# The first softmax's exponentials straight out of PSUM: one ScalarE instruction per head, with the negated maximum as bias and the sum accumulated

## The chip, the cores and the metric

The kernel runs on all 8 cores of one Trainium2 chip; each core works alone on its own 512 tokens and no data passes between cores. The time of a run is that of the slowest core, in microseconds (us) on the device. Five engines run side by side, each through its own queue in order: TensorE (PE; its weight loads are PEld), VectorE (DVE), ScalarE (ACT), GpSimd (POOL) and SyncE (SP, which issues the DMAs). An instruction that waits for a semaphore holds up everything behind it in its engine's queue.

## The reference, cut to what matters

Two layers stand one behind the other. The first is a cross attention with 16 heads over 77 keys, a residual and a layer norm; the second a Mamba2 block (input projection, short convolution, state space scan, gate, output projection) and another cross attention.

```python
def _L0_xattn_ref(query, key, value, mask, Wq, bq, Wk, bk, Wv, bv, Wo, bo, gamma, beta):
    ...
    scores = jnp.einsum('bqhd,bkhd->bhqk', q, k) / np.sqrt(D_HEAD).astype(np.float32)
    scores = jnp.where(mask[:, None, :, :], -jnp.inf, scores)
    probs = jax.nn.softmax(scores, axis=-1)
    out = jnp.einsum('bhqk,bkhd->bqhd', probs, v).reshape(B, Lq, HEADS * D_HEAD)
    out = out @ Wo + bo
    x = query + out
    ...
```

```python
        h = _mamba2_block(x, ...)
        return _cross_attention(h, encoder_out, encoder_padding_mask, ...)
```

The softmax of `scores` over 77 keys, 16 heads a token, is the "first softmax" here. The second attention's softmax (8 heads) is left as it is.

## The kernel before

A core takes 8 tiles of 128 tokens: tiles 0 to 3 are the first 512 tokens of the sequence, of which only the running state is wanted, tiles 4 to 7 are its own (for the cores of a first half, the state is set to zero in between). After a prologue that joins the weights, a software pipeline runs: in iteration i each engine calls its list of steps, each for tile i minus a lag, in an order written out by hand (`steps` in each engine's block, run by `run_steps`). Lag 0 is the first attention's scores and softmax, lag 1 its product, residual and norm (`attend0`, `y0_add` to `y0_norm`), lag 2 the input projection and the convolution (`hn_norm`, `turn_hn`, `hn_move`, `project_bc`, `project_dt`, `project_in`, `conv_in_bc`, `conv_in_x`, `dt_in`, `dt_first`, `conv_x_first`, `conv_x_rest`), lags 3 and 4 scan, gate and output, lag 5 the second attention. Iterations 0 to 7 have a first softmax; iteration 8 and the four behind it (with `last_steps`) have none.

The first softmax of a tile t: TensorE writes the scores of 6, 6 and 4 heads into the PSUM banks ps0, ps1, ps2 (`scores0`). For each of the three groups VectorE takes the maximum of each head (L758) and subtracts it on the way to SBUF tile sc0 (L764); ScalarE takes one exponential over the whole group in SBUF (L562). VectorE then sums all 16 heads in one instruction (`s0_sums`, L870), zeroes the sums of rows that are masked whole (L872), takes the reciprocal (L874), and GpSimd multiplies (`s0_norm`, L521). In the next iteration TensorE turns the result (`turn_probs0`), ScalarE moves it (`p0_move`, L568), and TensorE multiplies it by the joined values (`attend0`).

On VectorE `s0_sums` stands between `dt_in` (L887, L889) and `dt_first` (L899 to L909), so it holds up the dt chain and the convolution (L934) behind it, which end with `y0_add` (L792); the norm that starts there leads to the next iteration's `hn_norm` (L843), `turn_hn` (L1147) and `hn_move` (L663).

Of the kernel before, what the change touches and what calls it, by code (L numbers as in the profile page):

```python
# [21 lines left out]
P = 128  # L22
# [137 lines left out]
def build(nc, a, out):  # L160
    ctx = ExitStack()
    with ctx:
# [46 lines left out]
        mx0, sm0 = sb("mx0", [P, H0]), sb("sm0", [P, H0])  # L209
# [39 lines left out]
        dt_ps = ps[2][:, 256:256 + HM]  # L249
# [19 lines left out]
        s0_sub = [sem(f"s0_sub{g}") for g in range(3)]  # L269
        s0_exp, s0_sum, s0_fix, s0_rec, s0_prob = (sem(n) for n in ("s0_exp", "s0_sum", "s0_fix", "s0_rec", "s0_prob"))  # L270
# [120 lines left out]
        def _(pool):  # L391
# [160 lines left out]
        def _(act):  # L552
# [158 lines left out]
            for part in range(3):  # L711
# [29 lines left out]
            s0_exps_rest(1)  # L741
            run_steps(SECOND, [s for s in steps[early:] if s[0] not in (s0_exps_rest, p0_move)], whole_only, carried_only)
# [8 lines left out]
        def _(dve):  # L751
            def shifted(groups, gs, sc, mx, ready, mxs, sub, turned, value, read):
# [92 lines left out]
            def s0_shift(gs, t):  # L845
                shifted(G0, gs, sc0[:, t % 2, :], mx0, s0_ready, s0_max, s0_sub, p0_turned, t + 1, max(t - 1, 0))

            def s0_shift_first(t):
                s0_shift((0,), t)

            def s0_shift_rest(t):
                s0_shift((1, 2), t)
# [179 lines left out]
            steps = [(from_state, 4), (conv_out, 3), (s0_shift_first, 0), (hn_norm, 2), (gate, 4), (s0_shift_rest, 0),  # L1032
# [35 lines left out]
        def _(pe):  # L1068
# [376 lines left out]
```

## Time and profile before

| | |
|---|---|
| median of 2 runs | 283.61 us (283.3 to 283.91) |
| the profiled execution | 283.27 us; span of its slowest core, core 2, 281.6 us |
| spans of the 8 cores | 274.8 to 281.6 us |
| busy on core 2 | PE 238.5 us (85%), DVE 201.9 (72%), ACT 119.0 (42%), POOL 119.0 (42%) |
| shifts on DVE (L764) | 640 ns (128x462) and 478 ns (128x308) each |
| first softmax, sums on DVE (L870) | 8 of 1432 ns |
| first softmax, exponentials on ACT (L562) | 590 ns (128x462) and 463 ns (128x308) each |

The rows come from core 2 of the profiled execution; times are counted from the start of its span, and 1.7 us of the execution lie outside it. Busy shares are means over prologue, pipeline and end; what a change in one stage is worth is read from the order of waits in that stage.

### The profile page before, as it was taken

What the parts mean: (1) busy time and instruction counts of PE and PEld (TensorE: products, weight loads), DVE (VectorE), ACT (ScalarE), POOL (GpSimd) and SP (SyncE); (2) the same over time, 40 slices, a digit from 0 to 9 for tenths busy, and PEclk for the clock granted to TensorE, in tenths of its full rate; (3) what the DMA queues carried; (4) which work ended last, traced back from release to release, by engine and by line L of the source; (5) the groups of instructions that cost most, each with busy time, mean ns of one, the idle gap of its engine ahead of it and who ended that gap; (6) DMA issues with size and microseconds to landing.
All of it is one profiled execution on the core that took longest, in us unless ns stands there. A gap on an engine that the chain in (4) does not pass through costs nothing. (4 is left out here: it accounts for less than half of the span.)

```text
span 281.6 us, 3789 instructions; the slowest of 8 cores (274.8 to 281.6 us)
## 1 busy us (share of the span) xinstructions
PE 238.5 (85%) x1153; PEld 183.9 (65%) x1153; DVE 201.9 (72%) x493; ACT 119.0 (42%) x332; POOL 119.0 (42%) x180
## 2 busy tenths in 40 slices
PE   5799699988976989969969959669967989599895
PEld 3796687775945947649648648358836667377683
DVE  5158822367887979978878989975795599966651
ACT  1035211244625367456456457226543544162521
POOL 9100600113622743544435376396568447533200
PEclk9579959999996899979979999968996999979999
DMA  4999600101010000010010000000000000000000
GB/s 103 283 279 264 194 2 0 41 1 27 11 28 13 1 24 19 0 39 0 3 39 1 2 19 0 3 16 2 1 0 1 3 0 0 19 2 19 1 21 19
DMA packets 10660, 10.56 MB, mean 38 GB/s; under 512 B 1808, under 2 KB 10000, under 8 KB 10640
## 3 DMA queue, kind: packets, MB, share of 16 engines
q1 hardware_dynamic: 10208, 9.87, 12.0%
q10 hardware_dynamic: 432, 0.45, 0.8%
q8 instruction: 10, 0.16, 0.3%
q14 instruction: 10, 0.08, 0.1%
HBM read 9.79 MB, written 0.52 MB: 37 GB/s over the span
## 5 line engine op out<-in xcount | busy, mean ns | idle before, releaser
L1139 PE MATMUL ps<-vo,pT 128*128 128x256 f32 (+1 forms) x200 | 46.8, 381 | 1.0 <-ACT pT L568 1.0
L1139 PEld LDWEIGHTS ps<-vo,pT 128*128 128x128 f32 (+1 forms) x200 | 36.8, 191 | 8.2 <-issue 4.0
L1122 PE MATMUL ps<-qk,xT 128*128 128x462 f32 (+1 forms) x96 | 37.1, 508 | 0.6 <-DVE qk L983 0.6
L934 DVE SCALAR_TENSOR_TENSOR xbc<-raw,cols,xbc 128x128 f32<-128x128 f32 x96 | 36.0, 389 | 1.1 <-ACT xbc L672 1.1
L521 POOL TENSOR_TENSOR sc<-sc,sm 128x1232 f32<-128x1232 f32 x8 | 18.0, 2248 | 30.2 <-DVE sm L874 30.2
L1160 PEld LDWEIGHTS ps<-hnT,w_in 128*128 128x128 f32 x180 | 25.5, 220 | 7.4 <-ACT hnT L663 5.6
L1160 PE MATMUL ps<-hnT,w_in 128*128 128x128 f32 x180 | 27.3, 308 | 1.6 <-ACT hnT L663 1.4
L1122 PEld LDWEIGHTS ps<-qk,xT 128*128 128x128 f32 x96 | 17.9, 191 | 13.3 <-issue 11.0
L562 ACT ACTIVATE sc<-sc 128x462 f32<-128x462 f32 (+1 forms) x32 | 16.4, 526 | 23.8 <-DVE sc L764 23.5
L435 POOL TENSOR_SCALAR st<-st 128x1 f32<-128x1 f32 x24 | 5.8, 243 | 46.5 <-ACT junk L605 23.9
L764 DVE TENSOR_TENSOR sc<-ps,mx 128x462 f32<-128x462 f32 (+1 forms) x32 | 17.9, 559 | 2.3
L758 DVE TENSOR_REDUCE mx<-ps 128x6 f32<-128x462 f32 (+1 forms) x32 | 17.6, 550 | 1.8 <-PE ps L1126 1.0
L672 ACT ACTIVATE xbc<-raw,cols 128x128 f32<-128x128 f32 x44 | 18.7, 484 | 0.5
L909 DVE SCALAR_TENSOR_TENSOR dts<-dts 128x8 f32<-128x8 f32 x48 | 17.2, 359 | 0.3
L525 POOL TENSOR_TENSOR xb<-xb,rv 128x256 f32<-128x256 f32 x8 | 5.8, 724 | 24.9 <-DMA xb<-in_x 24.9
L568 ACT COPY pT<-ps 128x512 f32<-128x512 f32 (+1 forms) x28 | 12.9, 489 | 7.5 <-PE ps L1132 7.3
L1132 PE MATMUL ps<-ident,sc 128*128 128x128 f32 (+1 forms) x100 | 15.3, 286 | 0.8 <-DVE vo L983 0.5
L516 POOL TENSOR_TENSOR xbc<-xbc,bc_part 128x128 f32<-128x128 f32 (+1 forms) x24 | 15.1, 628 | 1.9
L1132 PEld LDWEIGHTS ps<-ident,sc 128*128 128x128 f32 (+1 forms) x100 | 12.3, 147 | 5.3 <-issue 2.7
L1147 PE MATMUL ps<-ident,hn 128*128 128x128 f32 x16 | 4.3, 364 | 13.3 <-DVE hn L843 13.3
L513 POOL TENSOR_TENSOR bc_part<-raw,cols 128x128 f32<-128x128 f32 (+1 forms) x24 | 13.0, 543 | 5.0 <-ACT xbc L672 3.7
L437 POOL TENSOR_TENSOR st<-st,mhalf 128x1 f32<-128x1 f32 x24 | 13.2, 549 | 2.0
(173 smaller groups left out, 500.8 us busy)
## 6 DMA issues: line engine op xcount, KB each, us to landing
w_in<-in_in_proj SPq DMA_DIRECT2D x1, 1288.0 KB, 19.6
wk<-in_Wk SPq DMA_DIRECT2D x4, 256.0 KB, 7.8
wqT<-in_WqT SPq DMA_DIRECT2D x1, 1024.0 KB, 14.1
xT<-in_xT SPq DMA_DIRECT2D x8, 128.0 KB, 2.2
wv<-in_Wv SPq DMA_DIRECT2D x1, 1024.0 KB, 12.0
wo<-in_Wo SPq DMA_DIRECT2D x1, 1024.0 KB, 15.7
xb<-in_x SPq DMA_DIRECT2D x8, 128.0 KB, 2.1
w_out<-in_out_proj SPq DMA_DIRECT2D x1, 512.0 KB, 14.4
```

The source lines that it names most:

```text
L516: pool.tensor_tensor(x, x, bc_part[:, 0:c - JB, :], ALU.add).then_inc(bc_tap[k], 1)
L521: pool.tensor_tensor(s, s, sm0[:, :].unsqueeze(2).to_broadcast([P, H0, SK]), ALU.mult).then_inc(s0_prob, 1)
L562: return act.activation(sc[:, h0 * SK:h1 * SK], sc[:, h0 * SK:h1 * SK], ACT.Exp)
L672: e = act.activation(xbc[:, t % 3, j, :], raw[:, j, HALO:], ACT.Identity, bias=cb[:, j:j + 1], scale=cw[:, j, HALO:TAPS])
L758: dve.tensor_reduce(mx[:, h0:h1], ps[g][:, 0:(h1 - h0) * SK].rearrange("p (h k) -> p h k", k=SK), axis=AX_X, op=ALU.max).then_inc(mxs[g], 1)
L764: dve.tensor_tensor(sc[:, h0 * SK:h1 * SK].rearrange("p (h k) -> p h k", k=SK), ps[g][:, 0:(h1 - h0) * SK].rearrange("p (h k) -> p h k", k ...
L909: i = dve.scalar_tensor_tensor(q, q, 1.0 / (23 - 2 * n), z2, ALU.add, ALU.mult)
L934: i = dve.scalar_tensor_tensor(x, raw[:, j, k - 1:k - 1 + P], cw[:, j, k - 1:k], x, ALU.mult, ALU.add)
L1122: pe.matmul(ps[g][:, 0:w], xT[:, k, :], qk0[:, k, h0 * SK:h0 * SK + w], start=(k == 0), stop=False)
L1132: m = pe.transpose(dst[0:rows, i * P:(i + 1) * P], sc[:, k * P:k * P + rows], ident[:, :])
L1139: m = pe.matmul(acc, pT[0:rows, k, :], vo[0:rows, k * D:(k + 1) * D], start=(k == 0), stop=(k == len(kts) - 1))
L1160: m = pe.matmul(ps[6 + g][:, c:c + P], w_in[:, k, DI + j * P:DI + (j + 1) * P], hnT[:, k, :], start=(k == 0), stop=(k == KD - 1))
```

## The change

VectorE no longer subtracts: it takes each head's maximum negated (`s0_most`), and ScalarE makes the exponential of each head by itself, reading PSUM, with the negated maximum as its bias and the sum accumulated into sm0 (`s0_exps`). So each tile has 16 exponentials of 128x77 in place of three, VectorE loses three shifts and one sum a tile, and `s0_sums` waits for all three groups of exponentials and does the masking and the reciprocal alone. The banks ps0 to ps2 are free once ScalarE is done, not once VectorE is; the sums are double buffered. ScalarE's list is written in another order: the move of the turned probabilities goes ahead of the second group, the third goes behind `conv_in_bc` and `dt_exps`; `u_move` goes behind `conv_in_x`, and on TensorE `turn_u` behind `project_in`. The dt projection writes into ps5 in place of ps2 and no longer waits for the softmax.

```diff
+            def s0_exps(g, t):
+
+                act.wait_ge(s0_max[g], t + 1)
+                act.wait_ge(p0_turned[2], max(t - 1, 0))
+                for hd in range(*G0[g]):
+                    at = (hd - G0[g][0]) * SK
+                    e = act.activation(sc0[:, t % 2, hd * SK:(hd + 1) * SK], ps[g][:, at:at + SK], ACT.Exp,
+                                       bias=mx0[:, hd:hd + 1], accum_out=sm0[:, t % 2, hd:hd + 1])
+                e.then_inc(s0_exp[g], 1)
...
+            def s0_most(gs, t):
+                for g in gs:
+                    h0, h1 = G0[g]
+                    dve.wait_ge(s0_ready[g], t + 1)
+                    dve.tensor_reduce(mx0[:, h0:h1], ps[g][:, 0:(h1 - h0) * SK].rearrange("p (h k) -> p h k", k=SK),
+                                      axis=AX_X, op=ALU.max, negate=True).then_inc(s0_max[g], 1)
...
             def s0_sums(t):
-                dve.wait_ge(s0_prob, t)
-                dve.wait_ge(s0_exp, t + 1)
-                dve.reduce_sum(sm0[:, :], sc0[:, t % 2, :].rearrange("p (h k) -> p h k", k=SK), AX_X).then_inc(s0_sum, 1)
-                dve.wait_ge(s0_sum, t + 1)
-                dve.scalar_tensor_tensor(sm0[:, :], mx0[:, :], ALL_MASKED, sm0[:, :], ALU.is_gt, ALU.mult).then_inc(s0_fix, 1)
+                for g in range(3):
+                    dve.wait_ge(s0_exp[g], t + 1)
+                sm = sm0[:, t % 2, :]
+                dve.scalar_tensor_tensor(sm, mx0[:, :], -ALL_MASKED, sm, ALU.is_lt, ALU.mult).then_inc(s0_fix, 1)
                 dve.wait_ge(s0_fix, t + 1)
-                dve.reciprocal(sm0[:, :], sm0[:, :]).then_inc(s0_rec, 1)
+                dve.reciprocal(sm, sm).then_inc(s0_rec, 1)
...
-                    pe.wait_ge(s0_sub[g], t)
+                    pe.wait_ge(s0_exp[g], t)
...
-            steps = [(conv_silu, 3), (h_square, 2), (s0_exps_first, 0), (hn_move, 2), (s0_exps_rest, 0),
+            steps = [(conv_silu, 3), (h_square, 2), (s0_exps_first, 0), (hn_move, 2), (p0_move, 1), (s0_exps_second, 0),
...
             def project_dt(t):
-                pe.wait_ge(s0_sub[2], upto(t + 3))
-                if t > 1:
-                    pe.wait_ge(cs_exp, t - 1)
-                    pe.wait_ge(gm_ready, full(t - 1))
-                pe.wait_ge(y_sum, full(t - 1))
+                pe.wait_ge(hnT_ready, t + 1)
```

On ScalarE, iteration 6 before, from the square of tile 4's h (`h_square`, L647): L562 are the exponentials of tile 6, L663 `hn_move`, L568 `p0_move`, L669 and L672 `conv_in_bc` and then `conv_in_x`, L685 `dt_exps`.

```order
L647 ACTIVATE junk,st<-h 128x256
L562 ACTIVATE sc<-sc 128x462
L663 ACTIVATE hnT<-ps,cols 128x128 x2
L562 ACTIVATE sc<-sc 128x462
L562 ACTIVATE sc<-sc 128x308
L568 COPY pT<-ps 128x512 x2
L669 COPY raw<-ps 128x2x128
L672 ACTIVATE xbc<-raw,cols 128x128 x2
L685 ACTIVATE dts<-dts 128x8
L669 COPY raw<-ps 128x4x128
```

The same place now (L655 are the exponentials, L675 `hn_move`, L681 and L684 the convolution's input, L697 `dt_exps`):

```order
L647 ACTIVATE junk,st<-h 128x256
L655 ACTIVATE sc,sm<-ps,mx 128x77 x6
L675 ACTIVATE hnT<-ps,cols 128x128 x2
L568 COPY pT<-ps 128x512 x2
L655 ACTIVATE sc,sm<-ps,mx 128x77 x6
L681 COPY raw<-ps 128x2x128
L684 ACTIVATE xbc<-raw,cols 128x128 x2
L697 ACTIVATE dts<-dts 128x8
L655 ACTIVATE sc,sm<-ps,mx 128x77 x4
L681 COPY raw<-ps 128x4x128
```

The last group of exponentials has moved behind `p0_move`, `conv_in_bc` and `dt_exps`, and ahead of `conv_in_x`.

On VectorE, iteration 6 before, from the first maximum of tile 6 to the dt chain of tile 4 (L865 adds to the state, L887 and L889 are `dt_in`, L899 begins `dt_first`):

```order
L758 TENSOR_REDUCE mx<-ps 128x6
L764 TENSOR_TENSOR sc<-ps,mx 128x462
L843 TENSOR_SCALAR hn<-h,st 128x256
...
L865 TENSOR_TENSOR state<-state,ps 128x512
L887 TENSOR_TENSOR dts<-ps,rv 128x8
L889 SCALAR_TENSOR_TENSOR dts<-dts 128x8
L870 TENSOR_REDUCE sm<-sc 128x16
L872 SCALAR_TENSOR_TENSOR sm<-mx,sm 128x16
L874 RECIPROCAL sm<-sm 128x16
L899 TENSOR_SCALAR dts<-dts 128x8
```

The same place now (L795 the maxima, L863 `hn_norm`, L882 the state, L903 and L905 `dt_in`, L915 `dt_first`):

```order
L795 TENSOR_REDUCE mx<-ps 128x6
L863 TENSOR_SCALAR hn<-h,st 128x256
L795 TENSOR_REDUCE mx<-ps 128x6
L795 TENSOR_REDUCE mx<-ps 128x4
L882 TENSOR_TENSOR state<-state,ps 128x512
L903 TENSOR_TENSOR dts<-ps,rv 128x8
L905 SCALAR_TENSOR_TENSOR dts<-dts 128x8
L888 SCALAR_TENSOR_TENSOR sm<-mx,sm 128x16
L890 RECIPROCAL sm<-sm 128x16
L915 TENSOR_SCALAR dts<-dts 128x8
```

The shifts and the sum are gone; the masking and the reciprocal still stand ahead of the dt chain.

## Rows read from the trace of the kernel before

**Rows 1.** Busy time by stretch, iterations 3 and 6; last PEclk, DMA, GB/s.
```profile
core 2: us, PE busy (x) PEld busy (x) DVE busy (x) ACT busy (x) POOL busy (x), PEclk, DMA share, GB/s
82.00:100.40 18.40, 14.20 (x72) 12.06 (x70) 15.53 (x44) 9.71 (x31) 7.82 (x15) 0.81 0.06 15
138.80:161.00 22.20, 19.46 (x94) 14.19 (x93) 18.82 (x49) 11.83 (x35) 10.41 (x16) 0.92 0.05 13
```

**Rows 2.** Timeline of VectorE, iteration 6: start, duration, [idle before <- releaser].
```profile
141.84 0.63 DVE L758 TENSOR_REDUCE mx<-ps 128x6 f32<-128x462 f32 x1
...
148.31 0.17 DVE L887 TENSOR_TENSOR dts<-ps,rv 128x8 f32<-128x8 f32 x1 [1.35 <-PE ps L1191]
148.51 0.17 DVE L889 SCALAR_TENSOR_TENSOR dts<-dts 128x8 f32<-128x8 f32 x1
148.59 1.43 DVE L870 TENSOR_REDUCE sm<-sc 128x16 f32<-128x1232 f32 x1
...
150.27 0.25 DVE L874 RECIPROCAL sm<-sm 128x16 f32<-128x16 f32 x1
...
150.82 2.05 DVE L903 TENSOR_TENSOR dts<-dts 128x8 f32<-128x8 f32 x1
...
160.55 0.42 DVE L792 SCALAR_TENSOR_TENSOR h<-ps,xb 128x256 f32<-128x256 f32 x1
```

**Rows 3.** Timeline of TensorE and GpSimd, iteration 6.
```profile
143.86 0.44 PE L1147 MATMUL ps<-ident,hn 128*128 128x128 f32 x2 [2.74 <-DVE hn L843]
150.60 2.25 POOL L521 TENSOR_TENSOR sc<-sc,sm 128x1232 f32<-128x1232 f32 x1 [5.88 <-DVE sm L874]
```

**Rows 4.** Timeline of ScalarE, iteration 6.
```profile
143.28 0.59 ACT L562 ACTIVATE sc<-sc 128x462 f32<-128x462 f32 x1 [1.55 <-DVE sc L764]
144.33 0.63 ACT L663 ACTIVATE hnT<-ps,cols 128x128 f32<-128x128 f32 x2 [0.46 <-PE ps L1147]
...
146.32 1.06 ACT L568 COPY pT<-ps 128x512 f32<-128x512 f32 x2
148.02 0.37 ACT L669 COPY raw<-ps 128x256 f32<-128x256 f32 x1 [0.64 <-PE ps L1160]
148.42 0.88 ACT L672 ACTIVATE xbc<-raw,cols 128x128 f32<-128x128 f32 x2
149.21 0.19 ACT L685 ACTIVATE dts<-dts 128x8 f32<-128x8 f32 x1
150.19 0.59 ACT L669 COPY raw<-ps 128x512 f32<-128x512 f32 x1 [0.79 <-PE ps L1160]
```

**Rows 5.** Timeline of ScalarE: a square with accumulated sum; eight small scalings out of PSUM.
```profile
207.63 0.51 ACT L583 ACTIVATE junk_x<-x,st 128x256 bf16<-128x256 f32 x1 [0.71 <-DVE st L973]
208.04 0.18 ACT L583 ACTIVATION_READ_ACCUMULATOR junk_x<-x,st 128x1 f32 x1
208.13 0.57 ACT L643 ACTIVATE seg<-ps 128x512 f32<-128x512 f32 x1
...
136.19 1.75 ACT L622 ACTIVATE dbxt<-ps,ecs 128x64 f32<-128x64 f32 x8 [0.33 <-POOL ecs L473]
```

**Rows 6.** Groups by line and shape: xcount | busy us, mean ns | idle before.
```profile
L562 ACT ACTIVATE sc<-sc 128x462 f32<-128x462 f32 x16 | 9.4, 590 | 16.1 <-DVE sc L764 15.8
L647 ACT ACTIVATE junk<-h 128x256 bf16<-128x256 f32 x8 | 3.3, 417 | 6.5 <-DVE h L807 6.5
```

**Rows 7.** Timeline of VectorE: first maximum and reciprocal, iterations 2 and 7.
```profile
66.19 0.63 DVE L758 TENSOR_REDUCE mx<-ps 128x6 f32<-128x462 f32 x1
...
72.98 0.25 DVE L874 RECIPROCAL sm<-sm 128x16 f32<-128x16 f32 x1
...
164.09 0.63 DVE L758 TENSOR_REDUCE mx<-ps 128x6 f32<-128x462 f32 x1
...
171.18 0.25 DVE L874 RECIPROCAL sm<-sm 128x16 f32<-128x16 f32 x1
```

**Rows 8.** Timeline of ScalarE and VectorE: iteration 1, and iteration 8.
```profile
57.94 0.59 ACT L568 COPY pT<-ps 128x512 f32<-128x512 f32 x1 [0.76 <-PE ps L1132]
63.49 0.42 DVE L792 SCALAR_TENSOR_TENSOR h<-ps,xb 128x256 f32<-128x256 f32 x1 [1.60 <-PE ps L1139]
200.22 0.69 DVE L964 SCALAR_TENSOR_TENSOR wk<-wk,ps 128x512 f32<-128x512 f32 x1 [0.66 <-ACT wk L689]
```

More of the change, by code:

```diff
@@ L268, in build @@
         s0_max = [sem(f"s0_max{g}") for g in range(3)]
-        s0_sub = [sem(f"s0_sub{g}") for g in range(3)]
-        s0_exp, s0_sum, s0_fix, s0_rec, s0_prob = (sem(n) for n in ("s0_exp", "s0_sum", "s0_fix", "s0_rec", "s0_prob"))
+        s0_exp = [sem(f"s0_exp{g}") for g in range(3)]
+        s0_fix, s0_rec, s0_prob = (sem(n) for n in ("s0_fix", "s0_rec", "s0_prob"))
         p0_turned = [sem(f"p0_turned{g}") for g in range(3)]
@@ L725, in _ @@
                     moves((range(QK_FILL, half), range(half, VT_FILL))[part])
-            steps = [(conv_silu, 3), (h_square, 2), (s0_exps_first, 0), (hn_move, 2), (s0_exps_rest, 0),
-                     (p0_move, 1), (conv_in_bc, 2), (dt_exps, 2), (u_move, 4), (conv_in_x, 2), (u_square, 4), (gate_tanh, 2),
+            steps = [(conv_silu, 3), (h_square, 2), (s0_exps_first, 0), (hn_move, 2), (p0_move, 1), (s0_exps_second, 0),
+                     (conv_in_bc, 2), (dt_exps, 2), (s0_exps_third, 0), (conv_in_x, 2), (u_move, 4), (u_square, 4), (gate_tanh, 2),
                      (p0_move_last, 1), (mask, -1), (x_move, 3), (decay, 3), (b_move, 3), (x_weigh, 3), (y0_square, 1), (x2_square, 4),
@@ L740, in _ @@
             p0_move(0)
-            s0_exps_rest(1)
-            run_steps(SECOND, [s for s in steps[early:] if s[0] not in (s0_exps_rest, p0_move)], whole_only, carried_only)
+            s0_exps_second(1)
+            s0_exps_third(1)
+            run_steps(SECOND, [s for s in steps[early:] if s[0] not in (s0_exps_second, s0_exps_third, p0_move)], whole_only, carried_only)
             run_steps(REST, steps, whole_only, carried_only)
@@ L843, in hn_norm, with s0_most_first, s0_most_rest @@
                 dve.tensor_scalar(hn, h[:, t % FULL, :], st[:, 5:6], None, ALU.mult).then_inc(hn_ready, 1)
[L845 to L852, printed above, removed]
+            def s0_most_first(t):
+                s0_most((0,), t)
+            def s0_most_rest(t):
+                s0_most((1, 2), t)
             def from_state(t):
@@ L1030, in _ @@
             dve.tensor_scalar(a_neg, a_neg, -1.0, -1e30, ALU.mult, ALU.max).then_inc(prep, 1)
-            steps = [(from_state, 4), (conv_out, 3), (s0_shift_first, 0), (hn_norm, 2), (gate, 4), (s0_shift_rest, 0),
+            steps = [(from_state, 4), (conv_out, 3), (s0_most_first, 0), (hn_norm, 2), (gate, 4), (s0_most_rest, 0),
                      (next_state, 4), (bound_state, 3), (dt_in, 2), (s0_sums, 0), (dt_first, 2), (conv_x_first, 2),
@@ L1053, in _ @@
             moves(range(VO_FILL, QK1_FILL))
-            s0_shift_first(1)
+            s0_most_first(1)
             moves(range(QK1_FILL, VO1_FILL))
             moves(range(VO1_FILL, FILLS))
-            s0_shift_rest(1)
-            run_steps(SECOND, [s for s in steps if s[0] not in (s0_shift_first, s0_shift_rest)], whole_only, {next_state})
+            s0_most_rest(1)
+            run_steps(SECOND, [s for s in steps if s[0] not in (s0_most_first, s0_most_rest)], whole_only, {next_state})
             run_steps(REST, steps, whole_only, {next_state})
@@ L1195, in attend0 @@
                 pe.wait_ge(y0_ready, t)
+                pe.wait_ge(dt_step, max(2 * t - 1, 0))
                 pe.wait_ge(hnT_ready, t)
@@ L1327, in _ @@
             steps = [(turn_xn, 5), (mix, 4), (scores0, 0), (turn_probs0, 1), (turn_hn, 2), (add_state, 4),
-                     (project_bc, 2), (project_dt, 2), (turn_u, 4), (project_in, 2), (attend0, 1), (turn_x, 3), (decays, 3), (turn_b, 3),
+                     (project_bc, 2), (project_dt, 2), (project_in, 2), (turn_u, 4), (attend0, 1), (turn_x, 3), (decays, 3), (turn_b, 3),
                      (project_out, 4), (decays_between, 3), (inherit, 3)]
```

21 lines of the change are left out of this document (12 added, 9 removed).

## The prediction

> **What bounds the kernel now.** I read three views in this order: the busy time by stretch, to see which engine is fullest in an iteration; the timelines of VectorE and ScalarE in one iteration, to see what each waits for; the same pair of instructions in every other iteration.
>
> Iteration 6 lasts 22.2 us [rows 1]. TensorE is busy for 19.46 us of it and VectorE for 18.82, ScalarE for only 11.83. TensorE is not the bound: it stands 2.74 us before it can turn tile 4's hn, because VectorE has not made it [rows 3]. What sets the pace is a ring. VectorE ends an iteration with y0_add (L792), whose norm leads to the next hn; that hn goes through TensorE and ScalarE to the projections; and VectorE takes them up with the dt chain and the convolution, at the end of which stands the next y0_add. In iteration 6 VectorE waits 1.35 us for the dt projection (L887), then makes the sums of the softmax (L870, 1.43 us), masking and reciprocal, done at 150.27 + 0.25 = 150.52. From there it runs without a pause worth counting to y0_add at 160.55 [rows 2]. So whatever sets back the reciprocal sets back the ring by as much. GpSimd's multiplication by the reciprocal starts at 150.60 and lasts 2.25 us [rows 3], and in it a VectorE instruction of 8 columns (L903) takes 2.05 us [rows 2]; that pair follows the reciprocal wherever it goes, so I leave it out of the sum.
>
> The stretch that the change touches is therefore the one from the end of the first maximum to the end of the reciprocal. In iteration 6 it is 141.84 + 0.63 = 142.47 to 150.52, 8.05 us [rows 2]. Read in the same way, iterations 2 to 7 have 6.41, 6.72, 6.36, 7.68, 8.05 and 6.71 us (six, 41.93 in all; the first and the last are in [rows 7]).
>
> **The change part by part.** *What it takes away.* VectorE loses three shifts and the sum of each tile. The sum is on the path: without it the reciprocal could end 1.43 us earlier. The first shift is also ahead of ScalarE's first exponential, which starts at 143.28 [rows 4] though the maximum is done at 142.47 [rows 2]; now it can start at 142.5. The other two shifts lie ahead of the 1.35 us for which VectorE waits anyway, and are worth nothing.
>
> *What it adds.* Sixteen exponentials of 128x77 on ScalarE in place of three, each with a pointer bias and a read of the accumulator. The nearest rows: a square of 256 columns with a pointer bias and an accumulated sum starts at 207.63, its read at 208.04, the next instruction at 208.13, so 0.50 us from one start to the next [rows 5]. A column costs (590 - 417) / (462 - 256) = 0.84 ns [rows 6], so 77 columns instead of 256 give 0.50 - 0.15 = 0.35 us a head. From below: eight scalings of 64 columns out of PSUM, with a pointer but no accumulator, take 1.75 us [rows 5], 0.22 each; a head cannot well be cheaper. From above: the durations without overlap, 0.51 - 0.15 + 0.18 = 0.54. I take 0.35, since its row has both bias and accumulator. A tile's exponentials then take 16 x 0.35 = 5.6 us on ScalarE, against 2 x 0.59 + 0.46 = 1.64 before.
>
> *Where they lie.* ScalarE has ten us of idle time in iteration 6, but not in this stretch, and VectorE's masking waits for the last of the three groups, ahead of which the new order has put hn_move, p0_move, conv_in_bc and dt_exps. Iteration 6, worked out from [rows 4]: the first exponential at 142.5; six heads, 2.1, to 144.6; hn_move, whose input is there at 144.33, 0.55 to the next start, 145.15; p0_move 1.0, 146.15; six heads to 148.25; conv_in_bc and dt_exps, 148.02 to 149.40 in the rows less the overlap of the last, 1.3, to 149.55 (the projection that it needs was there at 148.02, so it no longer waits); four heads, 1.4, and 0.1 for the last read, 151.05; masking and reciprocal, which took from 150.02 to 150.52 [rows 2], 0.5, to 151.55. That is 9.1 us from the maximum, against 8.05: plus 1.05. All in all ScalarE works through the stretch with no gap in it, and the sum that VectorE saves has been replaced by more than itself in a queue.
>
> *The other iterations.* The chain is 7.8 us plus conv_in_bc and dt_exps, which move one block less in the tiles of the first half: 0.85 in iterations 2 to 4, 0.95 in 5, 1.3 in 6 and 7. Six chains give 6 x 7.8 + 3 x 0.85 + 0.95 + 2 x 1.3 = 52.9, and iteration 2 has 0.25 more, as its hn comes after the first six heads. 53.15 - 41.93 = 11.2 us more for the six iterations; iterations 2, 4 and 7, in which the old chain was short, lose 2.3 to 2.5 each, 5 and 6 about 1.
>
> *The edges.* Iteration 0: the prologue waits for weights behind it, and I count nothing; if that cover is thin, it costs up to 1. Iteration 1: behind the move of tile 0's probabilities (57.94 to about 59.0) now stand ten heads, 3.5 us, so the last move ends near 62.95; about 0.9 of products behind it give 63.85 where y0_add began at 63.49 [rows 8]: plus 0.4. Iteration 8 has no softmax, only turn_u and u_move moved: conv_in_x goes ahead by about 0.6, but the gate's tanh, for which VectorE already waits 0.66 [rows 8], goes back by as much; between -0.6 and +0.6 I take +0.6, as the wait shows which of the two comes last. From there on, some 80 us, nothing changes but its start.
>
> *Banks.* ScalarE now holds ps0 to ps2 until its exponentials end, near 151, but the next scores start near 157, and decays behind them; the double buffer of sums costs nothing. conv_in_x starts at about 150.95 instead of 150.19 [rows 4], and its first block is ready well ahead of the convolution, which follows the reciprocal by over 3 us.
>
> *Sum.* 11.2 + 0.4 + 0.6 = 12.2 us on the profiled execution's 283.27 (span 281.6): **295.5 us**. That execution lies 0.3 below the median of the runs, so the median is the same in what counts.
>
> **The rivals.**
>
> *The work moves off the fuller engine and is hidden: faster.* For it speaks that VectorE has 18.82 us of work in 22.2 and ScalarE 11.83 [rows 1], and that the removed sum stood on the path. If the last exponential ended before the dt projection is taken up (L889, ends 148.68), the reciprocal would end at 149.2, 1.4 earlier, in each of six iterations: 8.4 us, 274.9. The point from which it decides: the chain without its heads is 3.5 us, and from 142.47 to 149.2 are 6.7, so a head would have to take under 0.20 us, less than the scalings without accumulator. The Trainium skill (Perfetto Trace Analysis, Optimizing Scalar/DVE Operations) says that when VectorE is saturated, handing work to ScalarE may make sense; the stretch's busy times look like that, and this rival is what the rule would give, but the same section charges every instruction an access overhead of its own, and here three become sixteen. Chance 0.06.
>
> *The accumulator read costs nothing: no change.* At 0.22 us a head the chains fall by 16 x 0.13 = 2.1 us each, 12.5 in six, and the sum becomes -0.3: 283. Break even is near 0.22 to 0.23. Against it: in [rows 5] the next instruction starts after the read does, 0.50 after the square. Chance 0.12.
>
> *The read does not overlap with another instruction that has a pointer: slower still.* At 0.54, 16 x 0.19 x 6 = 18.2 more and 1.9 in iteration 1: 315.6. Chance 0.06.
>
> *TensorE's clock.* Every us that the ring loses is one more for which TensorE stands still before turn_hn. In iteration 3 the granted clock was 0.81 on the mean, a mix of its levels 2.4 and 1.2 GHz; in iteration 6 it was 0.92 [rows 1]. Slower matmuls are mostly hidden, because ScalarE's chain, not TensorE, now sets the stretch; I let it widen the range by 2 us and give it no chance of its own.
>
> **How the numbers follow.** The forecast has 0.76. Within it a head may take 0.32 to 0.42 (3 us less, 6.7 more), and if some iterations have slack that I did not see, 3 to 4 us of the loss go: 288 to 304 holds it, and leaves out the first, most of the second and the third rival. A measurement of this kernel tells about 2% from no change, 278 to 289.3. Faster takes the first rival, 0.06; same takes the second and the lowest edge of the forecast, 0.14; slower has 0.80.
>
> **What would show it.** In the profile of the changed kernel: 128 exponentials of 128x77, a new one every 0.35 us in its group, each with a read; ScalarE about 32 us busier by starts and more by durations; VectorE some 25 us less busy, but with a new wait of 2 to 3 us in every iteration, at the masking (L888), released by ScalarE's exponentials; TensorE's wait at turn_hn longer by one to two us. The stretch from maximum to reciprocal should be 8.5 to 9.2 us in iterations 2 to 7. The forecast is wrong if heads come every 0.25 us or less, or if the masking does not wait for ScalarE.

## The result, and the profile after

| | before | after |
|---|---|---|
| median of the runs taken together | 283.81 us (10 runs) | 292.53 us (11 runs) |
| ratio, after to before | 1 | 1.0272, 95% interval 1.0221 to 1.0323 |
| profiled execution, span of its slowest core | 283.27 us, 281.6 us (core 2) | 292.83 us, 291.0 us (core 5) |

In some executions the cores of one half of the chip run slower, whatever the kernel; the medians count these executions, the ratios leave them out. The changed kernel is slower by 2.7% (the ratio), some 7.7 us (the medians lie 8.7 apart); forecast were 12.2. VectorE lost 20.9 us of busy time (201.9 to 181.0), ScalarE took on 26.7 (119.0 to 145.7). Three lines of the page carry the change: busy us and mean ns of one, then the idle time ahead of the group and what ended it.

```profile
L655 ACT ACTIVATE sc<-ps,mx 128x77 f32<-128x77 f32 x128 | 40.1, 354 | 9.0 <-DVE mx L795 9.0
L655 ACT ACTIVATION_READ_ACCUMULATOR sc<-ps,mx 128x1 f32 x128 | 30.2, 236 | 0.0
L888 DVE SCALAR_TENSOR_TENSOR sm<-mx,sm 128x16 f32<-128x16 f32 x8 | 1.4, 176 | 23.5 <-ACT sc L655 23.5
```

The means mislead: 354 and 236 ns would be 0.59 us a head. What a head costs is read from starts, in ScalarE's timeline of iteration 6 (it answers to [rows 4]):

```profile
148.19 0.33 ACT L655 ACTIVATE sc<-ps,mx 128x77 f32<-128x77 f32 x1 [0.78 <-DVE mx L795]
148.42 0.20 ACT L655 ACTIVATION_READ_ACCUMULATOR sc<-ps,mx 128x1 f32 x1
148.51 0.32 ACT L655 ACTIVATE sc<-ps,mx 128x77 f32<-128x77 f32 x1
148.72 0.20 ACT L655 ACTIVATION_READ_ACCUMULATOR sc<-ps,mx 128x1 f32 x1
148.81 0.32 ACT L655 ACTIVATE sc<-ps,mx 128x77 f32<-128x77 f32 x1
...
150.02 0.65 ACT L675 ACTIVATE hnT<-ps,cols 128x128 f32<-128x128 f32 x2
150.53 1.10 ACT L568 COPY pT<-ps 128x512 f32<-128x512 f32 x2
151.47 0.39 ACT L655 ACTIVATE sc<-ps,mx 128x77 f32<-128x77 f32 x1
...
153.29 0.47 ACT L681 COPY raw<-ps 128x256 f32<-128x256 f32 x1
153.79 0.88 ACT L684 ACTIVATE xbc<-raw,cols 128x128 f32<-128x128 f32 x2
154.58 0.19 ACT L697 ACTIVATE dts<-dts 128x8 f32<-128x8 f32 x1
154.68 0.30 ACT L655 ACTIVATE sc<-ps,mx 128x77 f32<-128x77 f32 x1
...
155.88 0.59 ACT L681 COPY raw<-ps 128x512 f32<-128x512 f32 x1
```

A head comes every 0.30 us, and from 148.19 to 155.88 ScalarE has no gap. On VectorE the same stretch (it answers to [rows 2]) ends in the new wait:

```profile
147.53 0.63 DVE L795 TENSOR_REDUCE mx<-ps 128x6 f32<-128x462 f32 x1
...
152.26 0.17 DVE L903 TENSOR_TENSOR dts<-ps,rv 128x8 f32<-128x8 f32 x1 [0.58 <-PE ps L1204]
152.46 0.17 DVE L905 SCALAR_TENSOR_TENSOR dts<-dts 128x8 f32<-128x8 f32 x1
156.12 0.18 DVE L888 SCALAR_TENSOR_TENSOR sm<-mx,sm 128x16 f32<-128x16 f32 x1 [3.49 <-ACT sc L655]
156.33 0.25 DVE L890 RECIPROCAL sm<-sm 128x16 f32<-128x16 f32 x1
...
156.88 2.06 DVE L919 TENSOR_TENSOR dts<-dts 128x8 f32<-128x8 f32 x1
...
166.62 0.42 DVE L812 SCALAR_TENSOR_TENSOR h<-ps,xb 128x256 f32<-128x256 f32 x1
```

From the maximum's end, 148.16, to the reciprocal's, 156.58, are 8.42 us, where [rows 2] had 8.05. From the reciprocal to y0_add it is 10.04 in place of 10.03: behind the reciprocal nothing changed but its start. Summed over iterations 2 to 7 (median of the eight cores) it is 52.04 in place of 52.07. The stretches from maximum to reciprocal of iterations 2 to 7 are 7.94, 7.94, 7.93, 8.05, 8.42 and 8.61 us on this core, in all 48.89 in place of 41.93. In iteration 6, y0_add to y0_add, ScalarE is now nearly as busy as VectorE (compare the second of [rows 1]):

```profile
144.13:166.62 22.49, 19.63 (x105) 14.46 (x103) 16.20 (x44) 14.90 (x64) 10.37 (x16) 1.00 0.05 12
```

The start of the pipeline differs from core to core (y0_add of iteration 1 at 57.94 to 63.49 us before, 58.34 to 64.22 after), so I compare two lengths that don't contain it, each the median of the eight cores of a profiled execution: the **ring**, from y0_add of iteration 1 to that of iteration 7 (six iterations), and **iteration 8**, from there to the next y0_add. The ring went from 118.17 (116.82 to 119.61) to 125.47 (125.22 to 125.84), **+7.30**; iteration 8 from 24.21 to 25.38, **+1.17**. In iteration 8 VectorE's wait for the gate's tanh, 0.66 in [rows 8], is now 1.70, since u_move stands ahead of that tanh; its wait for `conv_in_x` ahead of the first tap of the convolution fell from 1.08 to 0.69. The first line is from the kernel before, the others from the changed one:

```profile
197.97 0.35 DVE L934 SCALAR_TENSOR_TENSOR xbc<-raw,cols,xbc 128x128 f32<-128x128 f32 x1 [1.08 <-ACT xbc L672]
...
206.50 0.35 DVE L950 SCALAR_TENSOR_TENSOR xbc<-raw,cols,xbc 128x128 f32<-128x128 f32 x1 [0.69 <-ACT xbc L684]
...
207.54 1.12 ACT L710 ACTIVATE uT<-ps,cols 128x128 f32<-128x128 f32 x4
...
209.79 0.69 DVE L980 SCALAR_TENSOR_TENSOR wk<-wk,ps 128x512 f32<-128x512 f32 x1 [1.70 <-ACT wk L701]
```

### The profile page after: what moved, and what is told of

Read it like the earlier page. It is cut to its first block and busy times, and to the rows that moved or that the text cites. A ratio compares the mean times of both kernels' runs of the same rounds, so it can differ in the third digit from the quotient of the medians.

```text
span 291.0 us, 3983 instructions; the slowest of 8 cores (283.5 to 291.0 us)
## 1 busy us (share of the span) xinstructions
PE 241.9 (83%) x1153; PEld 185.5 (64%) x1153; DVE 181.0 (62%) x461; ACT 145.7 (50%) x564; POOL 119.0 (41%) x180
## 3 DMA queue, kind: packets, MB, share of 16 engines
q1 hardware_dynamic: 10208, 9.87, 12.2%
## 5 line engine op out<-in xcount | busy, mean ns | idle before, releaser
L1155 PE MATMUL ps<-vo,pT 128*128 128x256 f32 (+1 forms) x200 | 47.5, 384 | 3.1 <-ACT uT L710 1.4
L655 ACT ACTIVATE sc<-ps,mx 128x77 f32<-128x77 f32 x128 | 40.1, 354 | 9.0 <-DVE mx L795 9.0
L1177 PEld LDWEIGHTS ps<-hnT,w_in 128*128 128x128 f32 x180 | 27.3, 232 | 8.1 <-ACT hnT L675 6.3
L1177 PE MATMUL ps<-hnT,w_in 128*128 128x128 f32 x180 | 29.1, 321 | 2.3 <-ACT hnT L675 2.3
L655 ACT ACTIVATION_READ_ACCUMULATOR sc<-ps,mx 128x1 f32 x128 | 30.2, 236 | 0.0
L1138 PEld LDWEIGHTS ps<-qk,xT 128*128 128x128 f32 x96 | 17.9, 191 | 13.3 <-issue 11.0
L435 POOL TENSOR_SCALAR st<-st 128x1 f32<-128x1 f32 x24 | 5.9, 245 | 48.4 <-ACT junk L605 24.1
L684 ACT ACTIVATE xbc<-raw,cols 128x128 f32<-128x128 f32 x44 | 18.7, 486 | 0.5
L1164 PE MATMUL ps<-ident,hn 128*128 128x128 f32 x16 | 4.1, 348 | 17.4 <-DVE hn L863 17.4
L568 ACT COPY pT<-ps 128x512 f32<-128x512 f32 (+1 forms) x28 | 13.2, 511 | 5.9 <-PE ps L1148 5.7
L888 DVE SCALAR_TENSOR_TENSOR sm<-mx,sm 128x16 f32<-128x16 f32 x8 | 1.4, 176 | 23.5 <-ACT sc L655 23.5
L1148 PEld LDWEIGHTS ps<-ident,sc 128*128 128x128 f32 (+1 forms) x100 | 12.3, 147 | 5.3 <-issue 2.7
L795 DVE TENSOR_REDUCE mx<-ps 128x6 f32<-128x462 f32 (+1 forms) x24 | 13.3, 576 | 1.8 <-PE ps L1142 1.8
```

Source lines behind the costliest of these rows:

```text
L568: e = act.copy(pT[:, 4 * g:4 * g + whole, :], bank[:, 0:whole * P].rearrange("p (k n) -> p k n", n=P))
L655: e = act.activation(sc0[:, t % 2, hd * SK:(hd + 1) * SK], ps[g][:, at:at + SK], ACT.Exp, bias=mx0[:, hd:hd + 1], accum_out=sm0[:, t % 2, ...
L684: e = act.activation(xbc[:, t % 3, j, :], raw[:, j, HALO:], ACT.Identity, bias=cb[:, j:j + 1], scale=cw[:, j, HALO:TAPS])
L795: dve.tensor_reduce(mx0[:, h0:h1], ps[g][:, 0:(h1 - h0) * SK].rearrange("p (h k) -> p h k", k=SK), axis=AX_X, op=ALU.max, negate=True).the ...
L1138: pe.matmul(ps[g][:, 0:w], xT[:, k, :], qk0[:, k, h0 * SK:h0 * SK + w], start=(k == 0), stop=False)
L1148: m = pe.transpose(dst[0:rows, i * P:(i + 1) * P], sc[:, k * P:k * P + rows], ident[:, :])
```

## The experiments

All are edits of the changed kernel, but for one of the kernel before. Each was timed beside runs of the kernel before on the same chip (medians 282.76 to 284.54 us); the ratios are to those. The changed kernel itself was not timed again beside them, so a difference to its 292.53 us goes across chips, and the arguments rest on ratios and rings. Ring and iteration 8 are as above. Two kernels leave work out and do not make the softmax whole: those without accumulator and with three exponentials and no sums.

| run | median us | ratio, 95% interval | ring | iteration 8 |
|---|---|---|---|---|
| before | 283.81 | 1 | 118.17 | 24.21 |
| after | 292.53 | 1.0272, 1.0221 to 1.0323 | 125.47 | 25.38 |
| heads without accumulator | 284.09 | 1.0059, 1.0016 to 1.0101 | 119.84 | 25.12 |
| three exponentials, no sums | 279.12 | 0.9888, 0.9828 to 0.9949 | 115.59 | 24.91 |
| two copies more | 296.58 | 1.0463, 1.0407 to 1.0519 | 129.66 | 25.06 |
| p0_move late | 287.92 | 1.0223, 1.0140 to 1.0306 | 121.34 | 25.60 |
| turn_u, u_move back | 288.85 | 1.0200, 1.0145 to 1.0254 | 125.41 | 24.77 |
| masking late | 297.04 | 1.0560, 1.0470 to 1.0650 | 131.98 | 25.20 |
| masking and multiplication late | 282.64 | 0.9974, 0.9933 to 1.0015 | 117.81 | 25.36 |
| before, with these two moves | 292.52 | 1.0289, 1.0220 to 1.0358 | 124.84 | 25.25 |
| one maximum per group | 282.96 | 0.9952, 0.9910 to 0.9994 | 118.32 | 25.54 |
| both late, p0_move last | 294.87 | 1.0263, 1.0159 to 1.0368 | 126.85 | 27.29 |
| both late, turn_u back | 282.76 | 0.9970, 0.9930 to 1.0010 | 117.80 | 25.10 |
| the same, p0_move late | 283.42 | 1.0004, 0.9970 to 1.0038 | 116.44 | 25.16 |

### What a head costs

```diff
-                                       bias=mx0[:, hd:hd + 1], accum_out=sm0[:, t % 2, hd:hd + 1])
+                                       bias=mx0[:, hd:hd + 1])
```

> As the changed kernel, but the sixteen exponentials of a tile have no accumulated sum; the denominators are made from the negated maxima in place of the sums, so the first softmax is not normalised rightly and only the time counts. Theory (the ring is lengthened by ScalarE's chain of heads): a head then comes every 0.21 to 0.23 us, as the scalings out of PSUM do, and not every 0.30; 16 x 0.08 = 1.3 us less in each stretch from the first maximum to the reciprocal, some 1.2 less in six iterations each where nothing else comes late, so 284 to 287 us. Rival (the accumulator's read runs beside the next exponential and costs nothing): the pitch stays 0.30 and the time 292.5.

284.09 us, the theory. ScalarE's timeline in iteration 6 of this kernel:

```profile
143.57 0.63 ACT L675 ACTIVATE hnT<-ps,cols 128x128 f32<-128x128 f32 x2 [0.42 <-PE ps L1164]
...
147.65 0.94 ACT L655 ACTIVATE sc<-ps,mx 128x77 f32<-128x77 f32 x4
148.48 0.59 ACT L681 COPY raw<-ps 128x512 f32<-128x512 f32 x1
```

Four heads take 148.48 - 147.65 = 0.83 us, 0.21 each; with the accumulator it is 0.30. So the read, which the rows list at 0.19 to 0.31 us, costs 0.09, 16 x 0.09 = 1.44 a tile. Of that the ring gives back 5.63 / 6 = 0.94 an iteration: in iteration 6 hn_move now stands 0.42 us for TensorE's turn of hn.

```diff
-                for hd in range(*G0[g]):
-                    ...
-                    e = act.activation(sc0[:, t % 2, hd * SK:(hd + 1) * SK], ps[g][:, at:at + SK], ACT.Exp,
-                                       bias=mx0[:, hd:hd + 1], accum_out=sm0[:, t % 2, hd:hd + 1])
+                h0, h1 = G0[g]
+                e = act.activation(sc0[:, t % 2, h0 * SK:h1 * SK], ps[g][:, 0:(h1 - h0) * SK], ACT.Exp, bias=mx0[:, h0:h0 + 1])
```

> As the changed kernel, but with one exponential per group (three a tile, with the bias of the group's first head) and no accumulated sum; each head's own maximum and its sum are left out of the first softmax, so only the time counts. VectorE stays relieved of shifts and sums, the orders and the waits are those of the changed kernel. Theory (the loss is the count of ScalarE's instructions in the stretch): three take about 1.6 us in place of 4.8; then the dt projection limits the stretch, which falls from 7.9 to 8.6 to some 6.2 to 6.6 us, 1.6 to 2 us in each of six iterations, and the time to 279 to 283, below the kernel before. Rival (the loss lies in the new places of the steps, the banks or the waits of TensorE, not in the number of instructions): 288 or more.

279.12 us, and the rival falls: with the orders, banks and waits of the changed kernel, but three instructions, the ring is 9.88 us shorter. VectorE's masking in iteration 6 still waits for ScalarE, so the dt projection does not yet limit the stretch, as the theory had it; but the wait is 0.95 to 1.36 us over the cores, where the changed kernel has 2.06 to 3.49:

```profile
143.67 0.17 DVE L886 SCALAR_TENSOR_TENSOR sm<-mx 128x16 f32<-128x16 f32 x1 [0.95 <-ACT sc L654]
```

### Is the queue the length of the ring?

```diff
+                if g == 2:
+                    act.activation(pad_to[:, t % 2 * 2, :], ps[2][:, 0:308], ACT.Copy)
+                    act.activation(pad_to[:, t % 2 * 2 + 1, :], ps[2][:, 0:308], ACT.Copy)
```

> As the changed kernel, with two copies of the third score bank (128x308, out of PSUM, into a buffer that nobody reads) more on ScalarE ahead of the third group of exponentials, about 0.4 us each. Theory (the ring is as long as ScalarE's queue up to the last head): 0.8 us more in each of seven iterations, 297.5 to 298.5 us. Rival (part of the queue is slack): under 295.

296.58 us, between the two. ScalarE's timeline shows why:

```profile
157.22 0.40 ACT L655 ACTIVATE pad_to<-ps 128x308 bf16<-128x308 f32 x1
157.53 0.41 ACT L656 ACTIVATE pad_to<-ps 128x308 bf16<-128x308 f32 x1
157.83 0.32 ACT L659 ACTIVATE sc<-ps,mx 128x77 f32<-128x77 f32 x1
```

The two copies put back the third group by 157.83 - 157.22 = 0.61 us, not by 0.8; six iterations make 3.7, and the ring grew by 4.19. What is put into the queue comes out in the ring at full length; there is no slack. The 0.5 us more than the copies stand in the stretches of iterations 4, 6 and 7, which grew by 0.7 to 1.0; why was not looked into. The other direction:

```diff
-            steps = [..., (hn_move, 2), (p0_move, 1), (s0_exps_second, 0),
-                     (conv_in_bc, 2), (dt_exps, 2), (s0_exps_third, 0), (conv_in_x, 2), ...
+            steps = [..., (hn_move, 2), (s0_exps_second, 0),
+                     (conv_in_bc, 2), (dt_exps, 2), (s0_exps_third, 0), (p0_move, 1), (conv_in_x, 2), ...
```

> As the changed kernel, but ScalarE moves the turned probabilities of the tile before (p0_move) behind the third group of exponentials, not ahead of the second. Theory (whatever stands in ScalarE's queue ahead of the last head lengthens the ring): 0.94 us less in the stretch of iterations 2 to 7, where the move is not late for TensorE's products behind the projections: 5 to 6 us less, 287 us. Rival (the stretch waits for hn and its projections, not for the queue): 292.5; and if the probabilities now come late for the products, slower than that.

287.92 us; the ring is 4.13 shorter, 0.69 an iteration of the 0.94 that p0_move held (151.47 - 150.53). That is a mean: by the median of the eight cores the stretches of iterations 2 to 5 fell by 1.0 to 1.1 each, that of 6 by 0.26 and that of 7 not at all. There the gain has turned into a wait of conv_in_bc for its projection (1.11 us in iteration 7), here in ScalarE's timeline of iteration 6:

```profile
146.29 0.37 ACT L681 COPY raw<-ps 128x256 f32<-128x256 f32 x1 [0.58 <-PE ps L1177]
```

### Iteration 8

```diff
-                     (dt_exps, 2), (s0_exps_third, 0), (conv_in_x, 2), (u_move, 4), (u_square, 4), (gate_tanh, 2),
+                     (dt_exps, 2), (s0_exps_third, 0), (u_move, 4), (conv_in_x, 2), (u_square, 4), (gate_tanh, 2),
...
-                     (project_bc, 2), (project_dt, 2), (project_in, 2), (turn_u, 4), (attend0, 1), ...
+                     (project_bc, 2), (project_dt, 2), (turn_u, 4), (project_in, 2), (attend0, 1), ...
```

> As the changed kernel, but TensorE's turn_u and ScalarE's u_move stand where they stood before (turn_u ahead of project_in, u_move ahead of conv_in_x). Theory: these two moves cost the end of the program what iteration 8 shows, 25.8 us from y0_add to the causal steps' end in place of 24.2, so 1.0 to 1.6 us less, 291 us. Rival: iteration 8 is longer because it begins at another phase of the state chain, and the moves are hidden: 292.5, or in the iterations with a softmax something is lost (294).

The wait for the tanh is back to what it was before the change. But the wait for conv_in_x, which the moves had cut to 0.69, is now 1.52, more than the 1.08 before the change: in the changed kernel turn_u also waits until VectorE has read the dt projection, which now lies in its bank, and TensorE stands 0.30 us ahead of it, which would make most of the difference. Iteration 8 is 0.6 us shorter, not the 1.0 to 1.6 expected; the ring is the same, 125.41.

```profile
203.15 0.35 DVE L950 SCALAR_TENSOR_TENSOR xbc<-raw,cols,xbc 128x128 f32<-128x128 f32 x1 [1.52 <-ACT xbc L684]
...
205.40 0.69 DVE L980 SCALAR_TENSOR_TENSOR wk<-wk,ps 128x512 f32<-128x512 f32 x1 [0.66 <-ACT wk L701]
```

The times (1.0145 to 1.0254 against 1.0221 to 1.0323) overlap, so the trace shows this term and the times do not tell it for sure. About half of the 1.17 us stands elsewhere: VectorE's wait in iteration 8 for TensorE's product, ahead of adding it to the state, is 1.07 before and 1.67 after (medians of the eight cores). It is 1.64 too in the kernel before with two other moves (below), whose iteration 8 takes 25.25 us with turn_u and u_move at their old places. So that part does not need these moves; the rival's other phase of the state chain would fit it, but was not shown.

### Where the masking stands

```diff
-                     (dt_in, 2), (s0_sums, 0), (dt_first, 2), (conv_x_first, 2),
+                     (dt_in, 2), (dt_first, 2), (conv_x_first, 2), (s0_sums, 0),
```

> As the changed kernel, but VectorE masks and inverts the sums behind the first half of the convolution's taps (conv_x_first), not ahead of the dt chain, so that the dt chain no longer stands behind the wait for ScalarE's last head. Theory (the ring is lengthened because VectorE's queue stands at the masking): VectorE takes up the dt chain when its exponential is there, 1.8 us earlier, and then waits a little for the convolution's input; 0.5 to 1.9 us less in each of six iterations, 282 to 289. Rival (GpSimd's multiplication, which starts behind the reciprocal, then falls on the taps and makes them wait as much, or the new late place stops the next tile): 291 to 295.

297.04 us: a miss, and worse than the rival said. The dt chain does start early, but GpSimd's multiplication still stands ahead of GpSimd's own taps and waits for the later reciprocal. GpSimd in iteration 6, and ahead of it VectorE's wait for the norm at the head of that iteration:

```profile
163.79 2.25 POOL L521 TENSOR_TENSOR sc<-sc,sm 128x1232 f32<-128x1232 f32 x1 [8.86 <-DVE sm L890]
```

```profile
150.93 0.48 DVE L827 SCALAR_TENSOR_TENSOR h<-hg,st,rv 128x256 f32<-128x256 f32 x1 [2.34 <-POOL st L437]
```

The taps then end only as the next y0_add starts, and what follows comes late one by one: the decay factors behind the taps on GpSimd, ScalarE's scalings and square behind those, and the norm. That wait of VectorE is 1.13 us at the head of the same iteration of the changed kernel. So I moved GpSimd's multiplication too:

```diff
-                      (u_scale, 4), (s0_norm, 0), (conv_bc, 2), (x_weight, 3), ...
+                      (u_scale, 4), (conv_bc, 2), (s0_norm, 0), (x_weight, 3), ...
```

> As the kernel with the masking and reciprocal behind the first taps, and with GpSimd's multiplication by the reciprocal behind its own taps (conv_bc) too. The former alone gave 297.0, and its trace shows GpSimd idle for 8.9 us ahead of the multiplication, with its taps queued behind that and ending with the next iteration's norm still to come. Theory (that queue took back what the earlier dt chain gave): 287 to 292, below the changed kernel. Rival (the multiplication slows VectorE's taps wherever it falls, and the earlier dt chain finds no input): 293 or more.

282.64 us, below both ranges: 14.4 less than with the first move alone, 9.9 less than the changed kernel. VectorE in iteration 6 of this kernel:

```profile
146.33 0.17 DVE L903 TENSOR_TENSOR dts<-ps,rv 128x8 f32<-128x8 f32 x1 [1.67 <-PE ps L1204]
...
147.75 0.59 DVE L915 TENSOR_SCALAR dts<-dts 128x8 f32<-128x8 f32 x1 [1.05 <-ACT dts L697]
...
152.65 0.16 DVE L888 SCALAR_TENSOR_TENSOR sm<-mx,sm 128x16 f32<-128x16 f32 x1
...
153.56 2.02 DVE L950 SCALAR_TENSOR_TENSOR xbc<-raw,cols,xbc 128x128 f32<-128x128 f32 x1
...
157.80 0.42 DVE L812 SCALAR_TENSOR_TENSOR h<-ps,xb 128x256 f32<-128x256 f32 x1
```

The masking waits for nobody, and the dt chain starts 6.6 us behind the end of the first maximum (141.14), where it was 8.3. Is it the change or the moves? The kernel before got the same two moves (the same edits of the two lists), and nothing else:

> The kernel before with the two moves alone: its sum, masking and reciprocal behind the first taps, GpSimd's multiplication behind its taps. Theory (the moves help the changed kernel because its VectorE stood there for ScalarE; in the kernel before VectorE itself fills that time with the sum of 1.4 us, so the move only puts the same work elsewhere and leaves a gap of 0.7 us): 283 to 288 us. Rival (the place of the multiplication is worth as much whoever makes the sum): 274 to 278, and then the change itself would still be a loss.

292.52 us: above the range of the theory, so a miss, and far from the rival. The reason given shows in the trace, only dearer than expected: VectorE now makes its sum of 1.42 us in the middle of its taps, where it has no wait to fill:

```profile
155.21 1.42 DVE L870 TENSOR_REDUCE sm<-sc 128x16 f32<-128x1232 f32 x1
```

From the start of the dt chain, 150.31 (L899), to y0_add, 161.82, are 11.5 us; in the kernel above, without the sum, 10.05. That leaves 6.67 / 6 = 1.1 us an iteration lost in its ring, more than the gap of 0.7 that I had expected. TensorE's granted clock is no reason: the ring is 124.5 to 125.6 us on all eight cores, with mean clocks from 0.85 to 0.91 over the span. Cut into three parts, each summed over the six iterations of the ring (medians of the eight cores, us), the traces show where the moves gain and lose:

| run | end of first maximum to start of dt chain | from there to y0_add | y0_add to end of next first maximum |
|---|---|---|---|
| before | 41.69 | 52.57 | 23.65 |
| before, with these two moves | 36.52 | 64.83 | 23.62 |
| after | 48.67 | 52.54 | 24.27 |
| masking late | 39.03 | 64.09 | 28.93 |
| masking and multiplication late | 38.10 | 55.40 | 24.25 |

In the kernel before the moves win 5.2 us ahead of the dt chain and lose 12.3 behind it. In the changed kernel they win 10.6, as VectorE no longer stands at the masking, and lose 2.9.

### Versions that might beat both

```diff
-                for hd in range(*G0[g]):
-                    ...
+                h0, h1 = G0[g]
+                e = act.activation(sc0[:, t % 2, h0 * SK:h1 * SK], ps[g][:, 0:(h1 - h0) * SK], ACT.Exp, bias=mx0[:, g:g + 1])
...
+            def s0_sums_early(t):
+                dve.wait_ge(s0_exp[0], t + 1)
+                dve.wait_ge(s0_exp[1], t + 1)
+                s0_sum_of(0, G0[1][1], t)
...
-                     (dt_in, 2), (s0_sums, 0), (dt_first, 2), ...
+                     (s0_sums_early, 0), (dt_in, 2), (s0_sums, 0), (dt_first, 2), ...
```

> The same softmax with one maximum per group of heads and row in place of one per head: three exponentials a tile with that maximum as bias, no accumulators; VectorE sums the first twelve heads while it waits for the dt projection and the last four behind it; p0_move behind the third group. Theory (three instructions in ScalarE's chain in place of thirty-two, a sum of which only the last four heads stand on the path): 0.5 to 0.7 us more in each of six iterations than the kernel with three exponentials and no sums, less up to 0.9 for the later p0_move: 276 to 283, so at or below the kernel before. Rival (VectorE's early sum delays the dt projection's step by more than it saves): 284 to 288.

282.96 us, in the range; 0.5% under the kernel before, with an interval that just leaves out 1. Its profiled execution does not show from where: ring and iteration 8 are 118.32 and 25.54 us, neither below the kernel before. The early sum takes 1.11 us of VectorE's wait and leaves 0.41 ahead of the dt projection, so it delays nothing:

```profile
142.77 1.11 DVE L883 TENSOR_REDUCE sm<-sc 128x12 f32<-128x924 f32 x1
144.28 0.17 DVE L911 TENSOR_TENSOR dts<-ps,rv 128x8 f32<-128x8 f32 x1 [0.41 <-PE ps L1212]
```

Three further ones start from the kernel with both moves (282.64). First p0_move behind conv_in_x, and turn_u and u_move back (turn_u as in the diff above):

```diff
-            steps = [..., (hn_move, 2), (p0_move, 1), (s0_exps_second, 0),
-                     (conv_in_bc, 2), (dt_exps, 2), (s0_exps_third, 0), (conv_in_x, 2), (u_move, 4), ...
+            steps = [..., (hn_move, 2), (s0_exps_second, 0),
+                     (conv_in_bc, 2), (dt_exps, 2), (s0_exps_third, 0), (u_move, 4), (conv_in_x, 2), (p0_move, 1), ...
```

> The changed softmax out of the ring: masking and reciprocal behind the first taps, GpSimd's multiplication behind its taps (these two alone gave 282.6), and with them ScalarE's p0_move behind conv_in_x, and turn_u and u_move at their old places. Theory: the dt projection, not ScalarE's queue, then limits the dt chain, 0.5 us earlier in each of six iterations, and iteration 8 gives 1.0: 278 to 280 us, below the kernel before. Rival (the later p0_move holds TensorE's products and with them y0_add): 282 to 286.

294.87 us: the rival, and beyond it. In iteration 6 (rows of core 0) TensorE's products wait for the moved probabilities, and at its head VectorE waits 3.44 us for the norm (3.43 or 3.44 on every core), where the changed kernel has 1.13; ScalarE's square for that norm stands behind scalings that come later with the products.

```profile
160.98 1.97 PE L1155 MATMUL ps<-vo,pT 128*128 128x256 f32 x8 [1.80 <-ACT pT L568]
```

```profile
149.61 0.48 DVE L827 SCALAR_TENSOR_TENSOR h<-hg,st,rv 128x256 f32<-128x256 f32 x1 [3.44 <-POOL st L437]
```

Then turn_u and u_move back alone (the diff of iteration 8), and with them p0_move behind the third group but ahead of conv_in_x (the diff of p0_move late):

> The changed kernel with masking and reciprocal behind the first taps and GpSimd's multiplication behind its taps (these two gave 282.6 us), and turn_u and u_move at their old places; p0_move stays where the change put it. Theory (the three edits act in different stretches and add up): 1 to 2 us below 282.6, about 281, 1% faster than the kernel before. Rival: the place of turn_u is hidden here, 282.6, no difference from the kernel before that can be told.

> The same, and p0_move behind the third group but still ahead of conv_in_x. Theory (with the masking late, ScalarE's queue up to dt_exps still sets the dt chain: it ends at 147.7 where its projection was there 0.6 earlier; the products of the probabilities start 1.1 us after the moved p0_move ends, so they do not wait): up to 0.5 us less an iteration, 278 to 280. Rival (conv_in_x, now behind p0_move, comes late for the taps instead, or the products wait as they did with p0_move behind conv_in_x): 281 to 286.

282.76 and 283.42 us: neither is below 282.64. The second has the shorter ring on the median core (116.44 against 117.80) but a wider spread, 115.98 to 119.44 against 117.56 to 118.18, and the time is that of the slowest core; from one execution each, that is an argument and not shown. No version that makes the softmax whole beats the kernel before by more than 0.5%.

## Why the prediction was right, and where it was off

*The ring and its place: right.* The forecast was 295.5 us (288 to 304), slower; measured 292.53. The loss lies in the stretch named, the masking waits for ScalarE in all eight tiles (23.5 us, in iterations 2 to 7 1.9 to 3.5 each), and behind the reciprocal all shifts as a whole, with one exception (GpSimd's multiplication, below). The copies put in and p0_move taken out show that the queue ahead of the last head is the ring.

*The price of a head: too high.* Taken were 0.35 us; it was 0.30, just outside the 0.32 to 0.42 that the range allowed a head. That is 16 x 0.05 x 6 = 4.8 us of the 11.2. With 0.30 the forecast chains make 53.15 - 4.8 = 48.35; measured were 48.89. The row it came from, a square of 256 columns out of SBUF, was the right kind (bias and accumulator), but the step down to 77 columns out of PSUM at 0.84 ns a column left 0.05 too much. Of this 0.02 may come from that row's start behind a wait: the first head of a group that starts behind one takes 0.32 (148.19 to 148.51). Whether PSUM or the price of a column makes the rest was not separated. The stretches were therefore 7.9 to 8.6 us, not 8.5 to 9.2.

*Iteration 8: the two moves about right, a wait left out.* Forecast were 0.6 us; measured 1.17. The two things that the forecast weighed both came: the wait for the tanh grew by 1.04, as a u_move of 1.0 us (207.54 to 208.54) went ahead of it, and that for conv_in_x fell by 0.39, together 0.65. The rest is VectorE's longer wait for TensorE's product ahead of the state (1.07 to 1.67), which the forecast did not have.

*Iterations 0 and 1: the size by luck.* From the end of tile 0's first maximum to y0_add of iteration 1 the median core takes 30.97 us before and 31.32 after, 0.35 more, where 0.4 were forecast for iteration 1. But from tile 1's first maximum on it is 13.63 and 13.74: only 0.11 of it lies in iteration 1, the rest in iteration 0, for which nothing was counted.

*GpSimd's multiplication: put at nothing, and it cost 0.6.* The forecast left it out, as it follows the reciprocal wherever it goes. In iteration 1 it followed it into the norm. On every core it ended 0.73 us behind y0_add before and 1.83 behind it now, and GpSimd's first step of the norm (L435), in the same queue, starts 1.91 behind y0_add in place of 1.34. On core 5, where y0_add starts at 64.22:

```profile
63.81 2.25 POOL L521 TENSOR_TENSOR sc<-sc,sm 128x1232 f32<-128x1232 f32 x1 [7.11 <-DVE sm L890]
66.14 0.25 POOL L435 TENSOR_SCALAR st<-st 128x1 f32<-128x1 f32 x1
```

From y0_add to the end of the next first maximum are then 3.97 us in place of 3.34; the 0.63 are in the ring and not in the six stretches.

*Busy time and TensorE:* VectorE lost 20.9 us, not 25, ScalarE gained 26.7, not 32. TensorE's wait ahead of turn_hn grew by 4.1 us over the program (17.4 against 13.3), well under the one to two an iteration that were forecast.

*The rivals.* Moving the work off the fuller engine was not hidden: that would have needed heads of under 0.20 us, and even a head without its accumulator took 0.21. (Its gain from its own rows, 150.52 - 149.2, is 1.3 us an iteration and not 1.4, so about 275.4 us.) At 0.21 the kernel was 0.6% slower than before, about the "no change" that the second rival gave for 0.22; the break-even, put at 0.22 to 0.23, thus lies a little lower. The third, a read that does not overlap, is out: the listed durations of a head add up to 0.49 to 0.74, the starts are 0.30 apart.

The Trainium skill (Perfetto Trace Analysis, Optimizing Scalar/DVE Operations) says that work may go from a saturated VectorE to ScalarE, and that grouping into larger operations can improve throughput if the engine is saturated, each operation having a data-access overhead of its own. The trace agrees with the second for the stretch in which ScalarE has no gap, and shows the price: 4.8 us a tile for sixteen heads at 0.30, of which 1.44 are the accumulators' reads, where three group exponentials took 1.64. The first it does not bear out here: VectorE was fuller by busy time, but at the masking it was the one that waited.

## What to carry to other kernels

Work moved off the fuller engine did not pay here, because the engine that took it had its free time elsewhere than in the stretch where the result is waited for; read that from starts in the timeline, not from busy shares. If there is none, try moving the wait: here, putting the consumer behind other work, together with the later step that stood in a third engine's queue for the result, gave back 9.9 us, about what the change had cost, while the first of the two moves alone cost 4.5 more, and both together made the kernel before 2.9% slower. Price a small instruction by the distance of starts in a run of its like, not by the listed durations.

## What the runs showed of the hardware

- An exponential of 128x77 out of PSUM with a bias by pointer comes every 0.21 us, with an accumulated sum every 0.30; the listed durations of the same instruction run from 0.30 to 0.43 us while the distance of starts stays 0.30.
- A copy of 128x308 out of PSUM, without a pointer, comes every 0.31 us: four times the columns for 0.10 more than such a head without its accumulator. Whether the pointer is what makes the small one dear was not isolated.
- While GpSimd's multiplication of 2.25 us runs, some VectorE instructions end only about when it ends: one of 8 columns took 2.06 us in the changed kernel (156.88 to 158.94, the multiplication 156.66 to 158.91), and with the multiplication later a tap of 128x128 took 2.02, which ahead of it takes 0.34. Others do not: y0_add, which reads PSUM, took its usual 0.42 inside the multiplication of iteration 1.
